# A graph-network cell: the adjacency turned by VectorE in 32-square blocks

**Profiler page.** How to read it: one execution, slowest core, us unless ns; L and a number is a source line. 1 busy time by engine, 2 the same in 40 slices (tenths; PEclk the granted TensorE clock), 3 DMA queues, 4 the chain that set the end, 5 groups by cost and what they waited for, 6 DMA issues and landing times.

```text
span 494.3 us, 11365 instructions
## 1 busy us (share of the span) xinstructions
PE 478.4 (97%) x3669; PEld 447.4 (91%) x3669; DVE 385.0 (78%) x761; ACT 208.2 (42%) x456; POOL 260.8 (53%) x273
## 2 busy tenths in 40 slices
PE   4899999999999999999999999999999999999994
PEld 3599999999999999999999999999999999999993
DVE  3568878778788777887877878877788787787874
ACT  2234444443443544444444344354444444434441
POOL 6777655565464564655556546555545555654000
PEclk9899999999999999999999999999999999999999
DMA  5226543445543345544344554334445334555211
GB/s 113 60 53 97 91 74 66 72 86 85 89 76 68 64 82 84 88 90 68 66 70 85 85 90 74 71 64 81 86 86 88 67 70 69 86 86 89 48 33 34
DMA packets 167091, 37.51 MB, mean 76 GB/s; under 512 B 161827, under 2 KB 162981, under 8 KB 167077
## 3 DMA queue, kind: packets, MB, share of 16 engines
q1 hardware_dynamic: 157796, 23.47, 27.7%
q0 software_dynamic: 8192, 13.15, 15.5%
q10 hardware_dynamic: 1088, 0.72, 0.5%
HBM read 27.85 MB, written 13.11 MB: 83 GB/s over the span
## 4 chain that ended last, share of the span: by engine, by line
PE 96%; DMA 1%; DVE 1%; ACT 0%; ACTq 0%; issue 0%; DVEq 0%
PE ps_r L586 22%; PE ps_z L586 21%; PE ps_in L586 17%; PE ps_u L575 10%; PE ps_hn L586 7%; PE ps_r L593 5%; PE ps_h L562 5%; PE ps_x L549 4%; PE ps_z L593 2%; PE ps_in L593 1%; DMA w_hh_sb<-in_L_rec_w_hh_dram 1%; PE ps_in L536 0%; PE ps_r L599 0%; PE ps_z L600 0%; DVE oT L509 0%; DVE u_lo L458 0%
## 5 line engine op out<-in xcount | busy, mean ns | idle before, releaser
L280 POOL DMA_INDIRECT h_nat<-in_L_rec_emb_dram,idx_all x256 | 257.1, 1004 | 192.2 <-PE ps_u L575 126.2
L357 ACT ACTIVATE n_sb<-p_sb 128x400 f32<-128x400 f32 x64 | 34.4, 538 | 142.0 <-DVE p_sb L489 142.0
L350 ACT ACTIVATE r_sb<-ps_r 128x400 f32<-128x400 f32 x64 | 32.4, 506 | 124.3 <-PE ps_r L593 124.3
L575 PE MATMUL ps_u<-AT,h_nat 64*128 64x100 f32 x1024 | 73.9, 270 | 0.0
L480 DVE SCALAR_TENSOR_TENSOR t_sb<-ps_hn,bhn_sb,r_sb 128x400 f32<-128x400 f32 x64 | 40.6, 634 | 38.9 <-ACT r_sb L350 37.8
L575 PEld LDWEIGHTS ps_u<-AT,h_nat 64*128 64x128 f32 x1024 | 68.8, 188 | 0.1
L492 DVE TENSOR_TENSOR d_sb<-hT,n_sb 128x400 f32<-128x400 f32 x64 | 36.8, 575 | 38.7 <-ACT n_sb L357 38.7
L458 DVE TENSOR_TENSOR u_lo<-ps_u,u_hi 128x800 fp32r<-128x800 f32 x64 | 62.9, 982 | 0.5 <-ACT u_hi L328 0.4
L328 ACT ACTIVATE u_hi<-ps_u 128x800 fp32r<-128x800 f32 x64 | 53.5, 835 | 0.6 <-PE ps_u L575 0.6
L586 PE MATMUL ps_in<-u_hi,C_hi 128*128 128x400 f32 x128 | 50.8, 397 | 0.0
L586 PE MATMUL ps_r<-u_hi,C_hi 128*128 128x400 f32 x128 | 44.4, 347 | 1.3 <-DVE v_rows L470 1.3
(11 more groups left out here) (100 smaller groups left out, 1108.9 us busy)
## 6 DMA issues: line engine op xcount, KB each, us to landing
out_dram<-oT SPq DMA_DIRECT2D x128, 100.0 KB
A_nat<-in_r_A_dram SPq DMA_DIRECT2D x128, 78.1 KB
h_nat<-in_L_rec_emb_dram,idx_all POOLq DMA_INDIRECT x256, 3.0
w_ih_sb<-in_L_rec_w_ih_dram ACTq DMA_DIRECT2D x1, 384.0 KB, 3.5
w_hh_sb<-in_L_rec_w_hh_dram ACTq DMA_DIRECT2D x1, 192.0 KB, 5.0
items_sb<-in_r_items_dram SPq DMA_DIRECT2D x1, 100.0 KB, 2.2
w_in_sb<-in_L_rec_w_in_dram ACTq DMA_DIRECT2D x1, 64.0 KB, 3.4
w_out_sb<-in_L_rec_w_out_dram ACTq DMA_DIRECT2D x1, 64.0 KB, 3.5
```

The source lines that it names most:

```text
L280: pool.indirect_dma_start(out=h_nat[j][:, t, :], out_offset=None, in_=emb, in_offset=bass.IndirectOffsetOnAxis(ap=idx_all[:, at:at + 1], a ...
L350: act.activation(r_sb[par][:, :], ps_r[:, 0:CT], ACT.Sigmoid).then_inc(r_made, 1)
L357: act.activation(n_sb[par][:, :], p_sb[par][:, :], ACT.Tanh).then_inc(n_made, 1)
L575: last = pe.matmul(u[:, :, g, :], h_nat[j][rows, g, :], AT[rows, :, g * N:g * N + N], start=True, stop=True)
```

**Old kernel.**

- time, median of 3 runs: 496.25 us (496.21 to 496.26)
- profiled execution, its time and its span: 496.19 us, 494.3 us
- busy: PE, DVE, ACT, POOL: 478.4, 385.0, 208.2, 260.8 us
- one step in the middle of the span: 7.31 us
- busy in two such steps (244.62 to 259.24 us): PE, DVE, ACT: 14.62, 11.84, 6.37 us
- load of items (100.0 KB): issue on SyncE, issue to landing: 0.40 us, 2.2 us
- cast to the high part of h^T on VectorE, one: 345 ns
- granted TensorE clock over the span: 0.994

**Task.**

```
hidden = emb[items]                                            # (512, 50, 128), 12501 rows in emb
input_in  = A[:, :, :50] @ (hidden @ w_in.T  + b_in)  + b_iah
input_out = A[:, :, 50:] @ (hidden @ w_out.T + b_out) + b_oah
gi = concat([input_in, input_out], 2) @ w_ih.T + b_ih          # 3 gates
gh = hidden @ w_hh.T + b_hh
r = sigmoid(i_r + h_r); z = sigmoid(i_i + h_i)
n = tanh(i_n + r * h_n)
out = n + z * (hidden - n)                                     # (512, 50, 128)
```

**Patch.** A is loaded so that each 32-square block of the 128 partitions holds 25 rows by 25 columns of it: partitions are (s, q, i) of 32-row groups, with q the half of the columns, and the free axis is (graph and half of its rows, direction, column). A chunk takes eight loads of 25 partitions in place of two of 100. VectorE turns all blocks of a chunk with one transpose instruction, two chunks ahead, and `aggregate` reads its result with no copy; the four TensorE turns, `ps_x` and the copy by ScalarE are gone. The indices, the gathered h and the bias rows follow the new order of partitions, and h is turned by a multiplication with a permutation (`used`), which puts the used rows first. ScalarE makes the high part of h^T from PSUM, which a cast on VectorE made. On VectorE the row sums (and now the turn of A) stand ahead of t, and the low part of u behind p.

```diff
-    ROWS = HALF + N
+    SQ = 32
+    PART = N // 2
+    ROWS = HALF + SQ + PART + 1
...
-    A_rows = A.rearrange("(c g q) i (d j) -> d c (q i) g j", g=CTILES, q=2, d=2)
+    A_squares = A.rearrange("(c s g) (b i) (d q j) -> c s q i (g b) d j", s=2, g=CTILES, b=2, d=2, q=2)
...
-        A_nat = pair("A_nat", [128, 2, CTILES, HALF])
+        A_sq = pair("A_sq", [128, 2 * CTILES, 2, SQ])
-        AT = sb("AT", [128, 2, CT // 2])
+        AT = pair("AT", [128, 2 * CTILES, 2, SQ])
...
             def load_A(c, par):
-                for d in range(2):
-                    sp.dma_start(A_nat[par][0:P2, d, :, 0:N],
-                                 A_rows[d, bass.ds(c, 1), :, :, :].rearrange("c p g j -> (c p) g j"))\
-                      .then_inc(A_loaded[par], 16)
+                for s in range(2):
+                    for q in range(2):
+                        at = s * HALF + q * SQ
+                        for d in range(2):
+                            sp.dma_start(A_sq[par][at:at + PART, :, d, 0:PART],
+                                         A_squares[bass.ds(c, 1), s, q, :, :, d, :].rearrange("c i g j -> (c i) g j"))\
+                              .then_inc(A_loaded[par], 16)
...
                 if not (number(c) and c + 2 >= NCH):
-                    sp.wait_ge(AT_done, c + 1)
+                    sp.wait_ge(AT_made, c + 1)
                     load_A(c + 2, par)
                 if par == 0 and not (number(c) and c < 2):
                     store(k - 1)
...
-            def place_A(c, par):
-
-                act.wait_ge(AT_done, c + 1)
-                if not (number(c) and c < 1):
-                    act.wait_ge(agg_done, c)
-                act.activation(AT[:, :, :], ps_x[:, 0:CT].rearrange("p (d t) -> p d t", d=2), ACT.Copy)\
-                   .then_inc(A_placed, 1)
-
+            def place_rows(c, par):
+
+                act.wait_ge(AT_made, c + 1)
                 if not (number(c) and c < 2):
                     act.wait_ge(z_done, c - 1)
-                act.activation(rs_bd[par][:, :], ps_x[:, 0:CT // 2], ACT.Copy).then_inc(rs_placed, 1)
+                act.activation(rs_bd[par][:, :].rearrange("p (g i) -> p g i", i=PART), AT[par][:, :, 0, 0:PART], ACT.Copy)\
+                   .then_inc(rs_placed, 1)
...
                 act.activation(dst, src, ACT.Copy).then_inc(hT_copied, 1)
+                if not (number(c) and c < 2):
+                    act.wait_ge(z_done, c - 1)
+                hi = hT_hi[par][:, :].rearrange("p (s g i) -> p s g i", s=2, g=CTILES)
+                act.activation(hi, src, ACT.Copy).then_inc(hT_hi_made, 1)
...
+            def turn_A(c, par):
+
+                dve.wait_ge(rs_put, c + 1)
+                if not (number(c) and c < 2):
+                    dve.wait_ge(agg_done, c - 1)
+                    dve.wait_ge(rs_placed, c - 1)
+                dve.transpose(AT[par][:].rearrange("p g d i -> p (g d i)"), A_sq[par][:].rearrange("p g d j -> p (g d j)"))\
+                   .then_inc(AT_made, 1)
...
-                dve.tensor_copy(hT_hi[par][:, :], hT[par][:, :]).then_inc(hT_hi_made, 1)
...
                     split_h(c + 1, 1 - par)
+                if not (number(c) and c + 2 >= NCH):
+                    put_row_sums(c + 2, k + 1, par)
+                    turn_A(c + 2, par)
...
                                          in1=r_sb[par][:, :], op0=ALU.add, op1=ALU.mult).then_inc(t_made, 1)
-                if not (number(c) and c + 2 >= NCH):
-                    put_row_sums(c + 2, k + 1, par)
-                if not (number(c) and c + 1 >= NCH):
-                    split_u(c + 1, 1 - par)
...
                 dve.tensor_tensor(p_sb[par][:, :], ps_in[:, 0:CT], t_sb[par][:, :], ALU.add).then_inc(p_made, 1)
+                if not (number(c) and c + 1 >= NCH):
+                    split_u(c + 1, 1 - par)
...
-                    last = pe.transpose(ps_h[:, t * 128:t * 128 + ROWS], h_nat[j][0:ROWS, t, :],
-                                        ident[0:ROWS, 0:ROWS])
+                    last = pe.transpose(ps_h[:, t * P2:t * P2 + ROWS], h_nat[j][0:ROWS, t, :], used[0:ROWS, 0:ROWS])
...
-                        last = pe.matmul(u[:, :, g, :], h_nat[j][rows, g, :], AT[rows, :, g * N:g * N + N],
-                                         start=True, stop=True)
+                        u = ps_u[:, s, 0:CT].rearrange("p (d g b i) -> p g d b i", d=2, g=CTILES, b=2)
+                        A_of = AT[par][rows, 2 * g:2 * g + 2, :, 0:PART].rearrange("p b d i -> p d b i")
+                        last = pe.matmul(u[:, g], h_nat[j][rows, g, :], A_of, start=True, stop=True)
...
                 if more:
-                    transpose_A(c + 1, k + par, 1 - par)
                     transpose_h(c + 1, m + (j + 1) // RING, (j + 1) % RING)
```

More of the change, by code:

```diff
@@ L44, in gnn_cell_kernel @@
     RS = 3
-    ONES = N + 2 * RS
-    A_rows = A.rearrange("(c g q) i (d j) -> d c (q i) g j", g=CTILES, q=2, d=2)
-    SQ = 32
+    ONES = PART + 2 * RS
+    A_squares = A.rearrange("(c s g) (b i) (d q j) -> c s q i (g b) d j", s=2, g=CTILES, b=2, d=2, q=2)
     NB = 2 * CT // SQ
     out_pairs = out.rearrange("(k b) i f -> k (b i) f", b=2 * CB).rearrange("k (tb t) (hq h) -> k hq t tb h", t=SQ, h=SQ)
-    items_rows = items.rearrange("(Q s q) i -> Q s q i", s=2, q=2)
+    items_rows = items.rearrange("(c b) i -> c (b i)", b=CB)
     ctx = ExitStack()
@@ L75, in gnn_cell_kernel @@
         ident = sb("ident", [128, 128])
+        used = sb("used", [128, 128])
         w_in_sb = sb("w_in_sb", [128, H])
@@ L94, in gnn_cell_kernel @@
         warm = sb("warm", [128, 1])
-        items_sb = sb("items_sb", [128, 2, 2, N], i32)
-        items_f = sb("items_f", [128, 2, 2, HALF])
-        items_neg = sb("items_neg", [128, 2, 2, HALF])
+        items_sb = sb("items_sb", [NCH, CT], i32)
+        items_f = sb("items_f", [NCH, CTILES, 4, SQ])
+        items_neg = sb("items_neg", [NCH, CT])
         idx_all = sb("idx_all", [128, B // 2], u32)
-        A_nat = pair("A_nat", [128, 2, CTILES, HALF])
-        rs = pair("rs", [128, CTILES, 2])
+        A_sq = pair("A_sq", [128, 2 * CTILES, 2, SQ])
+        rs = pair("rs", [128, 2 * CTILES, 2])
         h_nat = [sb(f"h_nat{j}", [128, CTILES, H]) for j in range(RING)]
-        AT = sb("AT", [128, 2, CT // 2])
+        AT = pair("AT", [128, 2 * CTILES, 2, SQ])
         rs_bd = pair("rs_bd", [128, CT // 2], fp32r)
@@ L120, in gnn_cell_kernel @@
         oT = sb("oT", [128, NB, SQ])
-        ps_x = bank("ps_x")
         ps_h = bank("ps_h")
@@ L138, in gnn_cell_kernel @@
         ident_made = sem("ident_made")
+        used_made = sem("used_made")
         weights_in = sem("weights_in")
@@ L151, in gnn_cell_kernel @@
         C_hi_made = sem("C_hi_made")
-        lo_rows_step = sem("lo_rows_step")
         b_rows_made = sem("b_rows_made")
@@ L163, in gnn_cell_kernel @@
         rs_put = sem("rs_put")
-        AT_done = sem("AT_done")
+        AT_made = sem("AT_made")
         hT_done = sem("hT_done")
@@ L173, in gnn_cell_kernel @@
         outT_done = sem("outT_done")
-        A_placed = sem("A_placed")
         rs_placed = sem("rs_placed")
@@ L207, in _ @@
         def _(sp):
-            sp.dma_start(items_sb[:, :, :, :], items_rows).then_inc(items_in, 16)
+            sp.dma_start(items_sb[:, :], items_rows).then_inc(items_in, 16)
             def load_A(c, par):
-                for d in range(2):
-                    sp.dma_start(A_nat[par][0:P2, d, :, 0:N],
-                                 A_rows[d, bass.ds(c, 1), :, :, :].rearrange("c p g j -> (c p) g j"))\
-                      .then_inc(A_loaded[par], 16)
+                for s in range(2):
[5 more added lines that the diff above has]
+                              .then_inc(A_loaded[par], 16)
             def load_column(at, b):
@@ L221, in _ @@
             load_column(b_sb[:, 1:2], b_out)
+            sp.wait_ge(A_zeroed, 1)
             load_A(0, 0)
@@ L261, in _ @@
             last.then_inc(h_zeroed, 1)
[L263 to L268, removed]
             pool.wait_ge(idx_made, 1)
@@ L316, in copy_h @@
                     act.wait_ge(d_made, c - 1)
-                src = ps_h[:, :].rearrange("p (g s i) -> p g s i", g=CTILES, s=2)[:, :, :, 0:N]
-                dst = hT[par][:, :].rearrange("p (s g i) -> p g s i", s=2, g=CTILES)
+                src = ps_h[:, 0:CT].rearrange("p (g s i) -> p s g i", g=CTILES, s=2)
+                dst = hT[par][:, :].rearrange("p (s g i) -> p s g i", s=2, g=CTILES)
                 act.activation(dst, src, ACT.Copy).then_inc(hT_copied, 1)
+                if not (number(c) and c < 2):
+                    act.wait_ge(z_done, c - 1)
+                hi = hT_hi[par][:, :].rearrange("p (s g i) -> p s g i", s=2, g=CTILES)
+                act.activation(hi, src, ACT.Copy).then_inc(hT_hi_made, 1)
             def split_u(c, par):
@@ L328, in split_u @@
                 act.activation(dst, src, ACT.Copy).then_inc(u_hi_made, 1)
-            place_A(0, 0)
+            place_rows(0, 0)
```

(89 more changed lines are left out.)

**Effect.** Slower: a run takes 12.2% more time than it did.

The changed kernel takes 556.11 us (median of 4 runs, 553.57 to 559.75) against 496.23 us before (4 runs, 494.81 to 496.26). The ratio is 1.122, with a 95% interval of 1.1147 to 1.1293: some 60 us slower. The profiled execution took 559.75 us with a span of 558.0 us.

A forecast was written before the change was run, and what follows sets the result against it. The prediction took a loop through stores, loads and VectorE to bound: 8.2 us until A is there plus 6.6 us of work, 14.8 us for two chunks against 14.62 before, losing about 0.1 us a step: 502 us, range 475 to 522.

The forecast's parts named there:

- The four turns of A leave TensorE, about 0.35 us a step, a step falls to about 6.98 us: On TensorE: removing A's four turns takes about 0.35 us off a 7.31 us step, leaving about 6.98 us.
- 475 us if nothing else binds: Whole kernel: with no other bound, 64 shorter TensorE steps save about 21 us, giving 475 us.
- VectorE has room on average: On VectorE: it gains a turn of 512 columns, about 0.7 us, and loses a 0.35 us cast, with room on average.
- A circle through the stores will bind: SyncE and VectorE: odd chunks' loads issue behind four stores; TensorE would wait for u's low part, about 0.1 us a step.
- The loop is 14.8 us ... 502 us: Store-load loop for two chunks: A there after 8.2 us, then 6.6 us of VectorE's work; 14.8 us, kernel 502 us.
- The smaller loads issue at 0.35 us each, the loop closes within 14.0 us: Rival on SyncE's load issues: shorter issues keep TensorE the bound, giving 476 us; chance of a faster kernel 0.38.

**Why the prediction was wrong.**

The main cause of the loss is SyncE's order. The load of A for each odd chunk is issued behind the four stores of the output, the stores wait for VectorE's turn of the output, and VectorE waits for that load before it can make t (the product of r and the candidate's h part), the low part of u and, 5.7 us of work later, the next output. One turn of this circle took 16.6 us for two chunks, against the 14.6 us for two chunks that TensorE set before. With only the loads moved ahead of the stores, and everything else of the change kept, the kernel took 478.5 us in place of 556.1 us, and VectorE's wait for A fell from 93.7 to 0.9 us.

- **"The four turns of A leave TensorE, about 0.35 us a step, a step falls to about 6.98 us."** Right. Once the circle was cut by the loads ahead of the stores, a step took 6.97 us and two chunks 13.92 us, against 14.60 before. The changed kernel couldn't show it, since TensorE was 9% of its chain.
- **"475 us if nothing else binds."** Nearly: 478.5 us with the loads ahead of the stores. In that run's trace the first product of h for the gates begins at 21.98 us against 19.02 us before, so some 3 us of the gain go to a longer start.
- **"VectorE has room on average."** Right: the turn of A took 0.711 us (about 0.7 was forecast), and at 6.97 us a step VectorE was busy for 6.2 us.
- **"A circle through the stores will bind."** Right in kind. The forecast's links were all there: stores, eight loads, landing, row sums, the turn of A, t, p, u, d, e, o and the turn of the output. TensorE waited for the low part of u, as forecast (its weight loads 34.7 us in all), and also for t (31.3 us).
- **"The loop is 14.8 us ... 502 us."** This is the step that failed, by the size of its terms for the loads: the loop took 16.6 us on average. The forecast gave 3.9 us to the issues of the eight loads behind the stores and 1.8 us from the end of the last issue to the landing, 5.7 us together. In the mean of 28 pairs in the middle of the trace they took 5.2 and 2.1 us, 7.3 us together. The rest was right: the stores' issue took 2.4 us as forecast, and VectorE's part 6.7 us against 6.6. Single issues lasted up to 2.18 us. The forecast took eight small loads as eight issues of about 0.5 us; it did not ask how a load of 25 partitions is spread over the DMA engines.
- **"The smaller loads issue at 0.35 us each, the loop closes within 14.0 us."** This other way was not open either: with half of the pieces of each load left out, only 2 of the 512 issues lasted longer than 0.65 us, and a pair still took 15.4 us.

What lengthened the issues was measured in two ways. With one row in 25 left out, so that a load covers 24 partitions, the kernel took 527.8 us: 28 of the 60 us came back for 4% fewer pieces of data. With half of the pieces of each load left out (a piece is 25 numbers of a row, 100 bytes) and the number of loads kept, it took 520.1 us. In both, the longest issues were shorter (at most 1.14 and 0.92 us), and the eight issues behind the stores took 4.2 and 3.9 us in place of 5.2; the landing stayed at 2.2 us, so its excess over the forecast's 1.8 us has another cause, which stays open. The packet counts bear on the spread: with half of the loads left out, 256 fewer, the sync queue counted 52480 packets fewer, which is the 51200 pieces and 5 for each load; with 24 partitions the count fell by exactly 512, as it does if a load has 12 such packets in place of 5. The trace lists them as packets of 4 bytes: 5346 on the sync queue in the changed kernel, 1280 fewer with half of the loads, 3584 more with 24 partitions. And of A's pieces of 100 bytes never more than 10 were under way at once with 25 partitions, but up to 22 with 24. The Trainium skill (DMA: Bandwidth & Descriptors, "Why a DMA increments its semaphore by 16 and not by 1") says that the last descriptor of each engine a transfer uses is a write to the semaphore, and that the number of engines is the largest up to 16 that divides the slowest dimension on both sides of the transfer; by that rule it is 5 for 25 and 12 for 24, and the counts of packets agree. That few engines make the issue wait is the likeliest reading of the run with 24 partitions; no row shows the engines one by one.

The number of loads counts as well: with four loads a chunk in place of eight at the same bytes, the kernel took 492.5 us, 27.5 us less than with eight. VectorE's order was not the cause of the loss: with the row sums back behind t it still took 548.5 us.

The range (475 to 522 us) failed for the same reason. The sum set a circle of 14.8 us against 14.62 us for two chunks before, a small difference between long chains, and the 1.8 us a pair that it left out are about 57 us over the 32 pairs. A range around such a sum has to carry the error of the whole chain.

**What to carry to other kernels.**

When one queue issues both stores and loads in program order, follow the circle store, load, landing, compute, next store, and compare its length with the step of the engine that binds; here cutting it, with no work saved, was worth 78 us. Splitting a load into several lengthens that circle through each issue, and a change of one partition in 25 can change how long the issues take: here 24 in place of 25, with that row left out, gave back 28 us. Issue prefetches ahead of stores that wait for late work.

**What the runs showed of the hardware.**

An issue on SyncE is not of fixed length: with 200 pieces on 25 partitions it lasted 0.26 to 2.18 us in the changed kernel and up to 2.85 us with half of the loads left out, with 100 pieces at most 0.92 us, and with 192 pieces on 24 partitions at most 1.14 us. Undisturbed issues followed one another every 0.45 us on 25 partitions and every 0.49 us on 24.

VectorE's turn in 32-square blocks took 0.711 us for 512 columns against 1.012 us for 800 (the output's turn): 1.05 ns for each further column. If it goes straight with the columns, which two sizes can't show, the fixed part is about 0.18 us, an estimate from these two.
